# Prologue of an attention and expert kernel: setting of constants moved between engines, fillers widened

### What is the reference?

```python
def reference(x, ...):
    x = x + attn(layernorm(x))       # q, k with rope; softmax(q k / sqrt(8)) v; output projection
    x = x + experts(layernorm(x))    # top 2 of 8, at most 384 slots per expert, relu MLP of 512
    return x
def attn(x):
    q, k = rope(x @ Wq.T + bq), rope(x @ Wk.T + bk)
    a = softmax(einsum('bhsd,bhed->bhse', q, k) / sqrt(8))
    return einsum('bhse,bhed->bhsd', a, x @ Wv.T + bv) @ Wo.T + bo
```

### What was edited?

ScalarE writes one half of the first key tile's ones, in four activations, and VectorE writes the other half before its first statistics; both halves stood in VectorE's program behind statistics. GpSimd sets the value tile VA before the blank rows, and sets the second QK tile (four memsets) and sends the blank rows in step -1 and no longer ahead of the first maxima. The 2 MB of zeros for `pairs` go out in four pieces in steps 4 to 7, not in one in step 0. VectorE does the shift of sequences 1 to 3 behind the first rotations. The transposes of sequences 4 to 7 move from heads 1 and 2 of step -1 to heads 6 and 8. The filler before each of the first 18 maxima has 512 columns and not 256, 8 fillers come between the first projections and the next transposes, and 5 in place of 10 later on.

```diff
--- before.py
+++ after.py
@@ -138,6 +138,7 @@
         warm = sb("warm", [128, 1])
 
         idle = sb("idle", [128, 2 * T], bf16)
+        one = sb("one", [128, 1])
 
         w1s = sb("w1s", [128, EXPERTS, HIDDEN])
         w2s = sb("w2s", [128, EXPERTS, CHUNKS, D])
@@ -309,15 +310,18 @@
                 if live(s + 1):
                     move_max(0, s + 1)
                 if s == 0:
-                    sp.wait_ge(blank_set, 1)
-                    sp.dma_start(pairs[0:PAIRS, :].rearrange("(p r) d -> p r d", r=PER_PART),
-                                 blank[:, 0:1, 0:D].to_broadcast([128, PER_PART, D])).then_inc(pairs_set, 16)
                     sp.dma_start(b1s[:], b1.rearrange("(e p) c -> p e c", p=128)).then_inc(w_in, 16)
                     sp.dma_start(b2s[:].rearrange("p e d -> p (e d)"),
                                  b2.rearrange("e d -> (e d)").partition_broadcast(128)).then_inc(w_in, 16)
                 if 1 <= s <= 4:
                     for e in (2 * s - 2, 2 * s - 1):
                         load_weights(e)
+                if 4 <= s <= 7:
+                    n = PER_PART // 4
+                    sp.wait_ge(blank_set, 1)
+                    sp.dma_start(
+                        pairs[0:PAIRS, :].rearrange("(p r) d -> p r d", r=PER_PART)[:, n * (s - 4):n * (s - 4) + n],
+                        blank[:, 0:1, 0:D].to_broadcast([128, n, D])).then_inc(pairs_set, 16)
 
             for parity in range(2):
                 sp.wait_ge(sent[parity], 16 + 16 * TILES * TOPK * BATCHES // 2)
@@ -480,7 +484,7 @@
                 i.then_inc(pos_ok, 1)
 
             pe.wait_ge(idle_set, 1)
-            spin(bank[5], 11)
+            spin(bank[5], 12)
             pe.wait_ge(id_in, 16)
             x_transpose((0,), bank[1])
             spin(bank[5], 1)
@@ -488,6 +492,7 @@
             pe.wait_ge(wqk_in, 16)
             project_qk(0)
             project_swapped(0, bank[0])
+            spin(bank[5], 8)
             x_transpose((1,), bank[1])
             spin(bank[5], 2)
             pe.wait_ge(xT_ok, 2)
@@ -495,7 +500,7 @@
             project_qk(1)
             project_swapped(1, bank[4])
             x_transpose((2, 3), psC)
-            spin(bank[5], 10)
+            spin(bank[5], 5)
             pe.wait_ge(wts_in, 16)
             pe.wait_ge(bv_ok, 1)
             pe.wait_ge(xT_ok, 3)
@@ -506,16 +511,16 @@
             for s in STEPS:
                 for h in range(HEADS):
                     if s < 0 and s * HEADS + h + LEAD >= 0:
-                        spin(bank[4], 1, T)
+                        spin(bank[4], 1)
                     if s == BATCHES:
                         spin(bank[0], {1: 3, 2: 2, 4: 2, 6: 12}.get(h, 0))
                     if s == BATCHES + 1:
                         spin(bank[0], {1: 1, 4: 3}.get(h, 0))
                     attend(s, h)
-                    if s == -1 and h == 1:
+                    if s == -1 and h == 6:
                         pe.wait_ge(qs_ev, 1)
                         x_transpose((4, 5), bank[0])
-                    if s == -1 and h == 2:
+                    if s == -1 and h == 8:
                         x_transpose((6, 7), bank[1])
                     if s == 0 and h == 0:
                         pe.wait_ge(xT_ok, 5)
@@ -677,6 +682,11 @@
                 act.wait_ge(gap_ok, b + 1)
                 fn(e2[:], gap[:], ACT.Exp).then_inc(e2_ok, 1)
 
+            act.wait_ge(idle_set, 2)
+            for h in range(HALF, HEADS, 2):
+                i = fn(QK[0][:, h:h + 2, 1], idle[:].rearrange("p (h t) -> p h t", h=2), ACT.Identity,
+                       bias=one[:])
+            i.then_inc(k_set[0], 1)
             norm1(0)
             copy_x(1, (0,), bank[1])
             norm1(1)
@@ -686,8 +696,6 @@
             copy_x(3, (2, 3), psC)
             for b in range(4, BATCHES):
                 norm1(b)
-            copy_x(4, (4, 5), bank[0])
-            copy_x(5, (6, 7), bank[1])
 
             for s in STEPS:
                 for h in range(HEADS):
@@ -705,8 +713,12 @@
                         second_rows(s - 2)
                     if h == 4 and live(s + 1):
                         copy_v(s + 1)
+                    if s == -1 and h == 6:
+                        copy_x(4, (4, 5), bank[0])
                     if h == 8 and live(s + 1):
                         copy_max(0, s + 1)
+                    if s == -1 and h == 8:
+                        copy_x(5, (6, 7), bank[1])
                     if h == at(s, 10, 2) and live(s - 1):
                         copy_on(s - 1)
                     if h == at(s, 11, 2) and live(s - 1):
@@ -744,9 +756,6 @@
                 ins.then_inc(dve_chain, 1)
                 dve.wait_ge(dve_chain, count.next())
 
-            def set_keys(n, half):
-                V.memset(QK[n][:, half * HALF:half * HALF + HALF, 1].bitcast(fp32), 1.0).then_inc(k_set[n], 1)
-
             def norm1_stats(b):
                 dve.wait_ge(x_in[b], 16)
                 for t in range(TILES):
@@ -853,19 +862,19 @@
                 V.tensor_tensor(pay[:, p, 1, :, D], pay[:, p, 0, :, D], e2[:], ALU.mult).then_inc(slot_ok, 1)
 
             V.memset(idle[:], 0.0).then_inc(idle_set, 1)
+            V.memset(one[:], 1.0).then_inc(idle_set, 1)
             V.memset(warm[:], 1.0).then_inc(warm_set, 1)
+            V.memset(QK[0][:, 0:HALF, 1].bitcast(fp32), 1.0).then_inc(k_set[0], 1)
             norm1_stats(0)
-            set_keys(0, 0)
             shift_norm1(0, 0, 1)
             norm1_stats(1)
             norm1_stats(2)
             norm1_stats(3)
-            shift_norm1(1, 3, 2)
-            set_keys(0, 1)
             dve.wait_ge(cst_in, 16)
             dve.wait_ge(wts_in, 16)
             rotate_qk(0)
             rotate_swapped(0, bank[0])
+            shift_norm1(1, 3, 2)
             split_rope(dve, V, 0)
             rotate_qk(1)
             rotate_swapped(1, bank[4])
@@ -1018,6 +1027,12 @@
             deviation1(0, 0)
             set_queries(0, 1).then_inc(q_set[0], 1)
             deviation1(1, 3)
+            link(G.memset(VA[:], 0.0))
+            for p in range(2):
+                for n in range(4):
+                    c = V_BASE[n] + 9 * (n % 2) + HD
+                    i = G.memset(VA[:, p, c:c + 32 * 7 + 1:32], 1.0)
+            i.then_inc(va_set, 1)
             link(G.memset(blank[:], 0.0))
             pool.wait_ge(cst_in, 16)
             link(G.tensor_scalar(spare[:], C[:, C_SPARE:C_SPARE + SLOT_TILES], 1.0, float(PAIRS - TOKENS),
@@ -1027,25 +1042,23 @@
                 for t in range(TILES):
                     G.tensor_scalar(tok[:, c, t:t + 1], C[:, C_TOK:C_TOK + 1], float(PER_PART), float(TOPK * t + c),
                                     ALU.mult, ALU.add)
-            link(G.memset(VA[:], 0.0))
-            for p in range(2):
-                for n in range(4):
-                    c = V_BASE[n] + 9 * (n % 2) + HD
-                    i = G.memset(VA[:, p, c:c + 32 * 7 + 1:32], 1.0)
-            i.then_inc(va_set, 1)
             split_rope(pool, G, 1)
             deviation1(4, BATCHES - 1)
-            for half in range(2):
-                set_queries(1, half).then_inc(q_set[1], 1)
-                G.memset(QK[1][:, half * HALF:half * HALF + HALF, 1].bitcast(fp32), 1.0).then_inc(k_set[1], 1)
-            pool.wait_ge(blank_set, 1)
-            for n in range(2):
-                G.dma_start(
-                    rows.rearrange("(n e p t) r -> n p e (t r)", n=2, t=SLOT_TILES, p=128)[n],
-                    blank[:].rearrange("p t r -> p (t r)").unsqueeze(1).to_broadcast(
-                        [128, EXPERTS // 2, SLOT_TILES * ROW])).then_inc(sent[n], 16)
-            G.dma_start(out[TOKENS:OUT_ROWS, :].rearrange("(t p) d -> p t d", p=128), blank[:, :, 0:D]
-                        ).then_inc(spare_ok, 16)
+
+            def set_second():
+                for half in range(2):
+                    set_queries(1, half).then_inc(q_set[1], 1)
+                    G.memset(QK[1][:, half * HALF:half * HALF + HALF, 1].bitcast(fp32), 1.0).then_inc(k_set[1], 1)
+
+            def blank_rows():
+                pool.wait_ge(blank_set, 1)
+                for n in range(2):
+                    G.dma_start(
+                        rows.rearrange("(n e p t) r -> n p e (t r)", n=2, t=SLOT_TILES, p=128)[n],
+                        blank[:].rearrange("p t r -> p (t r)").unsqueeze(1).to_broadcast(
+                            [128, EXPERTS // 2, SLOT_TILES * ROW])).then_inc(sent[n], 16)
+                G.dma_start(out[TOKENS:OUT_ROWS, :].rearrange("(t p) d -> p t d", p=128), blank[:, :, 0:D]
+                            ).then_inc(spare_ok, 16)
 
             for s in STEPS:
                 if live(s - 2) and s != BATCHES:
@@ -1054,8 +1067,12 @@
                     deviation2(s - 1)
                 if s == BATCHES:
                     dispatch(s - 2)
+                if s == -1:
+                    blank_rows()
                 if live(s + 1):
                     split_max(s + 1, 1)
```

(4 more changed lines are left out.)

### What did one profiled run look like?

The page is one execution under the profiler, slowest core; times in us unless marked ns, Lnnn a source line. Parts: engine busy times, 40 slices in busy tenths (PEclk is TensorE's granted clock), DMA queues, the critical chain, the costliest instruction groups (busy, mean ns, idle before and its releaser), DMA issues.

```text
span 266.9 us, 5216 instructions
## 1 busy us (share of the span) xinstructions
PE 228.8 (86%) x1824; PEld 155.8 (58%) x1824; DVE 172.8 (65%) x481; ACT 122.5 (46%) x263; POOL 128.4 (48%) x203
## 2 busy tenths in 40 slices
PE   7596999989999999999999999889789999996000
PEld 2354656656666666666666665555336999996000
DVE  4694465668789889899898892414502777875060
ACT  2515100664858668587676968762203233321000
POOL 6739900403335654665547254351660275666222
PEclk9997555599999999999999999999999999999655
DMA  7225340059560632805513010000008001011382
GB/s 227 62 55 166 120 170 0 9 169 282 153 193 15 200 111 85 231 12 142 181 53 112 2 35 11 18 20 4 7 0 237 15 39 43 39 42 41 126 294 80
DMA packets 27514, 25.37 MB, mean 95 GB/s; under 512 B 3251, under 2 KB 23369, under 8 KB 27488
## 3 DMA queue, kind: packets, MB, share of 16 engines
q1 hardware_dynamic: 23616, 18.07, 23.2%
q0 software_dynamic: 2240, 4.97, 5.3%
q10 hardware_dynamic: 1632, 1.99, 2.2%
HBM read 10.36 MB, written 8.64 MB: 71 GB/s over the span
## 4 chain that ended last, share of the span: by engine, by line
PE 72%; DMA 6%; POOL 6%; DVE 6%; issue 5%; ACT 3%; POOLq 1%; ACTq 0%; DVEq 0%; SPq 0%
PE bank L388 17%; PE bank L425 12%; PE bank L598 8%; PE bank L356 5%; PE bank L393 5%; DMA P<-pairs 3%; PE bank L371 2%; PE bank L583 2%; PE bank L587 2%; PE bank L584 2%; PE bank L382 2%; PE bank L454 2%; PE bank L439 2%; POOL rows L1003 2%; PE bank L344 2%
## 5 line engine op out<-in xcount | busy, mean ns | idle before, releaser
L787 DVE TENSOR_REDUCE negmax<-bank 128x2 f32<-128x512 f32 x128 | 82.9, 684 | 16.0 <-PE bank L393 15.6
L619 ACT ACTIVATE P<-bank 128x512 f32<-128x512 f32 x128 | 71.7, 594 | 35.4 <-PE bank L388 33.7
L393 PE MATMUL bank<-QK 62*128 62x256 f32 x256 | 62.6, 341 | 2.0 <-DMA QK<-parts 1.1
L388 PE MATMUL bank<-QK 64*128 64x256 f32 x256 | 56.9, 320 | 3.4 <-ACT P L619 2.0
L388 PEld LDWEIGHTS bank<-QK 64*128 64x128 f32 x256 | 37.9, 191 | 24.0 <-issue 14.8
L393 PEld LDWEIGHTS bank<-QK 62*128 62x128 f32 x256 | 41.4, 205 | 7.0 <-issue 3.9
L1003 POOL DMA_INDIRECT rows<-pay,dest x32 | 32.2, 1006 | 22.4 <-DVE pay L853 14.6
L425 PE MATMUL bank<-P,VA 128*32 128x256 f32 x512 | 34.8, 390 | 0.9 <-ACT P L619 0.9
L344 PE MATMUL bank<-idle 128*128 128x512 bf16 (+1 forms) x118 | 32.6, 402 | 2.5 <-DMA rows<-pay,dest 1.3
L1080 POOL DMA_INDIRECT pairs<-P,token x24 | 23.4, 974 | 19.3 <-DVE P L947 11.7
L598 PE MATMUL bank<-w2s,P 128*128 128x128 f32 x192 | 23.0, 275 | 0.0
(11 more groups left out here) (117 smaller groups left out, 335.7 us busy)
## 6 DMA issues: line engine op xcount, KB each, us to landing
QK<-parts SPq DMA_DIRECT2D x48, 128.0 KB
pairs<-blank SPq DMA_DIRECT2D x1, 2048.0 KB, 9.1
w1s<-w SPq DMA_DIRECT2D x8, 256.0 KB, 4.2
w2s<-w SPq DMA_DIRECT2D x8, 256.0 KB, 4.6
rows<-blank POOLq DMA_DIRECT2D x2, 780.0 KB, 7.2
QK<-rows SPq DMA_DIRECT2D x8, 195.0 KB, 3.7
xin<-x SPq DMA_DIRECT2D x8, 128.0 KB, 3.5
P<-pairs SPq DMA_DIRECT2D x2, 512.0 KB, 6.3
```

Source lines behind the costliest of these rows:

```text
L388: return mm(score_ps[h % 2][:, T * t:T * t + T], q[head_rows(b), h, 1, 128 * t:128 * t + 128], q[head_rows(b), h, 0, :], start=True, stop= ...
L393: return mm(max_bank(b * HEADS + h)[:, T * t:T * t + T], q[used, h, 0, 128 * t:128 * t + 128], q[used, h, 1, :], start=True, stop=True)
L619: fn(P[:, h % 8], score_ps[h % 2][:], ACT.Exp, scale=float(HD) ** -0.5).then_inc(prob_ok, 1)
L787: V.tensor_reduce(negmax[:, h // HALF, :, h % HALF], max_bank(g)[:].rearrange("p (t k) -> p t k", t=TILES), axis=AX.X, op=ALU.max, negate= ...
```

### How long did it take before?

| what | value |
|---|---|
| time, median of 3 runs | 275.36 us (269.18 to 275.77) |
| the profiled execution, its own time | 269.03 us |
| its span in the profile | 266.9 us |
| busy share of the span: PE, DVE, ACT, POOL | 86%, 65%, 46%, 48% |
| TensorE clock granted in the 40 slices, tenths | 9997555599999999999999999999999999999655 |
| first pass of the first head begins | 21.01 us |
| first maximum begins (VectorE) | 23.16 us |
| first head of step 0 begins (TensorE) | 47.04 us |

### What was predicted before the run?

It took the serial chain to the first maxima, then half-clock TensorE, as the bound; gains of 2.5, 8.5 and perhaps 2 us less 2 to 3 us stall gave about 10 us off; predicted 262 us, range 255.5 to 272.5.

### Did it help?

Change in run time: +0.93%.

| | before | after |
|---|---|---|
| median of 13 runs each | 273.59 us (268.92 to 277.35) | 276.22 us (270.18 to 278.08) |
| ratio to before, 95% interval | 1 | 1.0093 [1.0056, 1.0131] |
| profiled execution, span | 266.9 us | 275.7 us |
| first pass of the first head | 21.01 us | 18.07 us |
| first maximum (VectorE) | 23.16 us | 21.08 us |

What follows compares the result with a forecast made beforehand.

Steps and rivals of the forecast that it cites:

- The shorter chain to the first maximum: Before the first maxima: two VectorE memsets, one of 1.76 us, leave the serial chain; first maximum 2.5 us earlier.
- the waits before and after the first three heads: TensorE around the first three heads: waits, 1.08 us of them on the DMA, partly filled; wider fillers keep it denser.
- the clock term: First maximum to step 0: if TensorE's clock holds, some 15.3 us instead of 23.9, giving about 8.5 us.
- step 0 from its opening to its last projections: Opening of step 0 at full clock: perhaps 2 us more gained.
- VectorE would then set the pace alone: First maxima at held clock: 18 maxima at about 0.74 us on VectorE plus 2 us of rotations and bias.
- The fillers as a cost: First 18 heads, if the clock falls: each pays about 0.2 us more filler at half clock.
- the other side: First maxima: clock falls all the same, TensorE still waiting about 1 us; 276 to 278 us; chance of slower 0.08.
- The late memsets: Ahead of the third sequence's rope: four GpSimd memsets, 7.2 us in all, charged at 2 to 3 us stall in step 0.
- the forecast case: Whole kernel with TensorE's clock held through the first maxima: 262 us predicted; chance of faster 0.68.
- Late zeros: Zeros sent in late pieces: forecast to cost nothing visible.

### Why was the prediction wrong?

The forecast was 262 us, faster; the kernel became 0.9% slower, a median of 276.22 us against 273.59 us. The main cause: TensorE's clock fell in the same place as in the kernel before, since TensorE still waited (1.43 us) for the first maximum. At half clock the wider fillers were added work on the busiest engine, about 3.3 us of it, and the memsets moved behind the first maxima stalled TensorE for another 2.8 us. Together these outweigh the earlier start: undone one at a time, they win back 1.4% and 1.5%, and both together 1.9%, which leaves the rest of the change 1% faster than the kernel before.

- **The shorter chain to the first maximum** was forecast at 2.5 us and gave 2.1 us (21.08 us against 23.16). This step held: the ones of half a key tile went to ScalarE, the other half to a time when VectorE had nothing to do.
- **That the waits before and after the first three heads would be partly filled, and TensorE be kept denser by wider fillers, so that the clock holds: this step failed.** Only the wait in front went. The heads began 2.9 us earlier and the first maximum 2.1 us earlier, so the wait behind the third head grew from 0.88 to 1.43 us. One filler stands there, in front of the fourth head; it ended at 20.39 us, and TensorE stood idle from there to 21.82 us. The clock was 0.50 from 26.7 to 46.7 us, as before, and there TensorE had no gap that a wider filler could close: it was busy 6.60 of 6.60 us from 33.4 to 40 us before the change and after it. The test: with the second tile set early, eight more fillers in front of the fourth head took up that wait, kept the clock at 1.00 and opened step 0 at 37.1 us and not at 47.1; the median was 261.64 us, beside 274.4 us for the kernel before. So the size of the clock term was about right: from the first maximum to step 0 it took 16.1 us, against 15.3 forecast and 23.8 before, and step 0 from its opening to its last projections 2.3 us less than before, against 2 forecast. Its condition was not met by this change. That VectorE would then set the pace alone did not hold: from 26.7 to 33.4 us it was busy 4.76 of 6.70 us, and TensorE 6.42.
- **The fillers as a cost** stood in the forecast only as the other side, at 0.2 us per head. In the chain of waits of the changed kernel, at half clock, a filler takes 0.54 us and the head 0.72 us, where before the filler took 0.33 us:

```profile
38.57 0.54 PE bank L348
39.12 0.72 PE bank L397 x2
```

  From the first maximum to step 0 it takes 26.4 us and not 23.8. With the fillers alone put back to 256 columns step 0 opened 3.3 us earlier and the ratio to the kernel before was 0.9954.
- **The late memsets**, four on GpSimd moved ahead of the third sequence's rope, were charged at 2 to 3 us. The wait that they cause was 2.76 us, and step 0 took 2.5 us more from its opening to its last projections. The chain shows it link by link: maxima of the first sequence, four memsets, rope, and only then the maxima that TensorE waits for.

```profile
45.00 0.22 POOL mparts L1022
45.22 1.74 POOL QK L977
...
50.46 1.75 POOL QK L1051
52.21 1.25 POOL rope L238
...
55.86 0.23 POOL mparts L1022
56.09 0.04 issue
56.13 0.60 PE bank L386 x2
```

  So the term was right for the changed kernel, and would have been far too small for the forecast case: with the wait filled and these memsets left late, TensorE waited 4.93 us, the clock fell again, and step 0's last projections came at 59.3 us against 50.7 us with the memsets early, 8.6 us. That kernel's median was 268.96 us, beside 269.29 us before, and its shortest run 264.53 us, beside 268.71 us. The two errors go together: with the clock held, TensorE came to the maxima that these memsets delay 6.0 us after the first memset began, and in the changed kernel 8.2 us after.
- **The way to the other side**, the clock falling all the same, was put at 276 to 278 us and is what happened. It should have had the larger chance: that TensorE "still waits about 1 us for the first maximum" stood in the same text, and in the kernel before the clock had fallen beside a wait of 0.88 us for it.
- With fillers and memsets both put back and the rest of the change kept, the kernel took 0.9904 of the time before (95% interval 0.9882 to 0.9925). Late zeros and late transposes are in that kernel too; neither was tried by itself, so a small price of theirs stays open. Open too is whether fillers of 256 columns would do with every wait filled: in the run that tried it (0.9761 of the time before) another wait of 1.19 us came first. And the eight fillers both end the wait and add matmuls; which of the two holds the clock, no run separates.

The Trainium skill ("TensorE: Matmul & The Clock Gate", section "What's actually happening") says that activity releases the throttle on TensorE's clock. The traces agree as to the fall, 1.00 with the wait filled and 0.50 without. They do not as to the return: from 26.7 to 46.7 us TensorE was busy all the time in the profile of the changed kernel, and the clock stayed at 0.50.

### What carries over to other kernels?

Wider fillers before every head did not hold the clock here; eight more at the one wait that was left did. After a chain is shortened, work out anew which wait is left and how long it is, whether the fillers in front of it are long enough to cover it, and what fillers elsewhere cost if the clock falls all the same. A memset that is moved off an early chain must be priced by what stands behind it in its engine's program at its new place, and at the pace that the kernel is meant to have. When two parts of a change depend on each other, test them together: with the wait filled the changed kernel's shortest run was 4.2 us below that of the kernel before, and with the second tile early as well it was 12.2 us below.

### What did the runs show of the hardware?

The clock did not come back while TensorE was fully busy for 20 us at 0.50, from 26.7 to 46.7 us in the changed kernel, with first passes of 62 rows by 256 columns, fillers, and a few transposes and projections. It came back in step 0, at a time that differed between kernels that open it within 0.5 us of each other: from 46.7 to 53.4 us it was 0.50 before, 0.87 after, and again 0.50 with the second tile set early. Nor does the length of one wait settle a fall: in the changed kernel TensorE waited 1.28 us at 6.6 us at a clock that stayed at 1.00, while with the wait for the first maximum filled and narrow fillers a wait of 1.19 us at 28.4 us was followed by a fall (0.72 from 26.7 to 33.4 us, then 0.50 to 46.7 us).
